# The last group's rows go through all experts, with gates, instead of through the lists

**Trace summary.** The page is one execution under the profiler, slowest core; times in us unless marked ns, Lnnn a source line. Parts: engine busy times, 40 slices in busy tenths (PEclk is TensorE's granted clock), DMA queues, the critical chain, the costliest instruction groups (busy, mean ns, idle before and its releaser), DMA issues.

```text
span 421.8 us, 10022 instructions
## 1 busy us (share of the span) xinstructions
PE 305.2 (72%) x3288; PEld 215.4 (51%) x3288; DVE 249.1 (59%) x758; ACT 227.0 (54%) x531; POOL 220.1 (52%) x332
## 2 busy tenths in 40 slices
PE   2749889999998999999999994221099899882000
PEld 1325566666665666665565553211088788662000
DVE  1414547768796795887879865637236556442072
ACT  3336688887986877868867624020066566550000
POOL 6883101233318637358266485876317777777400
PEclk9999999999999998999999895555579999998555
DMA  3499989997976959857855010101124444331166
GB/s 103 139 240 235 257 195 280 245 327 179 258 220 162 287 152 231 232 133 214 214 163 155 2 43 10 30 25 33 42 66 106 100 113 105 100 94 33 26 245 195
DMA packets 61667, 63.16 MB, mean 150 GB/s; under 512 B 9793, under 2 KB 58437, under 8 KB 61617
## 3 DMA queue, kind: packets, MB, share of 16 engines
q1 hardware_dynamic: 52844, 52.98, 47.5%
q0 software_dynamic: 5120, 6.69, 5.3%
q10 hardware_dynamic: 3652, 2.86, 2.1%
HBM read 40.00 MB, written 23.40 MB: 150 GB/s over the span
## 4 chain that ended last, share of the span: by engine, by line
PE 29%; POOL 27%; issue 22%; DMA 11%; DVE 4%; ACT 2%; SPq 2%; ACTq 1%; POOLq 0%; DVEq 0%
POOL z_list L1222 15%; PE ps L603 5%; PE ps L615 5%; PE ps L508 4%; PE ps L448 4%; DMA z_in<-z_list 3%; DMA k_blk<-y_list 3%; PE ps L489 2%; POOL ln L1189 2%; POOL y_list L1266 2%; PE ps L595 2%; POOL ln L1197 2%; PE ps L492 2%; POOL x_all L1229 1%; DMA z_list<-rows_out,row_at 1%
## 5 line engine op out<-in xcount | busy, mean ns | idle before, releaser
L823 DVE TENSOR_REDUCE maxima<-ps 100x4 fp32r<-100x400 f32 x128 | 72.7, 568 | 62.2 <-PE ps L448 60.8
L678 ACT ACTIVATE probs<-ps 100x400 f32<-100x400 f32 x128 | 64.6, 504 | 42.6 <-PE ps L492 41.2
L1222 POOL DMA_INDIRECT z_list<-rows_out,row_at x64 | 64.9, 1013 | 21.1 <-issue 17.6
L448 PE MATMUL ps<-k_blk,q_rows 128*100 128x400 f32 x128 | 57.7, 451 | 11.5 <-DMA q_rows<-q_split 6.6
L672 ACT COPY ps<-causal 100x400 f32<-100x400 f32 x126 | 63.5, 504 | 4.2 <-DVE maxima L823 4.1
L1241 POOL TENSOR_TENSOR attn_t<-nd,r_den 128x200 f32<-128x200 f32 x16 | 9.8, 610 | 76.7 <-DVE r_den L841 76.7
L508 PE MATMUL ps<-probs,v_all 100*32 100x100 f32 x1024 | 49.6, 266 | 0.0
L489 PE MATMUL ps<-shifts,picks 116*100 116x400 f32 x128 | 48.6, 379 | 1.0 <-issue 1.0
L508 PE MATMUL ps<-probs,den_mask 100*32 100x100 f32 x1024 | 46.7, 255 | 0.0
L492 PE MATMUL ps<-q_blk,k_rows 128*100 128x400 f32 x128 | 45.4, 355 | 0.0
L757 ACT ACTIVATE z_cols<-ps,cols 128x256 f32<-128x256 f32 x32 | 18.0, 564 | 47.7 <-PE ps L595 47.7
(11 more groups left out here) (181 smaller groups left out, 551.0 us busy)
## 6 DMA issues: line engine op xcount, KB each, us to landing
k_split<-k_part SPq DMA_DIRECT2D x32, 200.0 KB, 3.9
q_split<-q_part SPq DMA_DIRECT2D x32, 200.0 KB, 3.2
k_blk<-k_split SPq DMA_DIRECT2D x64, 100.0 KB, 3.4
q_rows<-q_split SPq DMA_DIRECT2D x16, 400.0 KB, 4.5
k_rows<-k_split SPq DMA_DIRECT2D x16, 400.0 KB, 4.1
q_blk<-q_split SPq DMA_DIRECT2D x64, 100.0 KB, 3.9
z_in<-z_list SPq DMA_DIRECT2D x32, 132.0 KB
x_all<-in_x SPq DMA_DIRECT2D x8, 200.0 KB
```

Source lines behind the costliest of these rows:

```text
L448: nc.tensor.matmul(bank, q_rows[:, n, b * T:(b + 1) * T], k_blk[:, n, :, b * T:(b + 1) * T], start=False, stop=True, skip_group_check=True ...
L678: nc.scalar.activation(probs[:, s % 4].rearrange("p j t -> p (j t)"), ps[0:T, BANK_ST + s % 2, 0:NT], ACT.Exp).then_inc(exped, 1)
L823: nc.vector.tensor_reduce(maxima[:, N % 2, at:at + HS], ps[0:T, BANK_S + s % 2, 0:NT].rearrange("p (j t) -> p j t", j=HS), AX_X, ALU.max). ...
L1222: pool.indirect_dma_start(z_list, bass.IndirectOffsetOnAxis(row_at[:, BG * k + b:BG * k + b + 1], 0), rows_out[:, g % 2, k, b], None).then ...
```

**Timings so far.**

| what | value |
|---|---|
| time, median of 3 (lowest, highest) | 426.39 us (423.31, 427.9) |
| profiled execution: its own time | 423.42 us |
| profiled execution: its span | 421.8 us |
| PE busy | 305.2 us (72%) |
| DVE busy | 249.1 us (59%) |
| ACT busy | 227.0 us (54%) |
| POOL busy | 220.1 us (52%) |
| chain that ended last | PE 29%, POOL 27%, issue 22%, DMA 11% |

**Computes.**

```python
z = _layernorm(x, ln_g, ln_b)
logits = jnp.einsum('bth,he->bte', z, rW) + rb
probs = jax.nn.softmax(logits, axis=-1)
topv, topi = jax.lax.top_k(probs, 2)
mask = jnp.sum(jax.nn.one_hot(topi, 8, dtype=probs.dtype) * topv[..., None], axis=-2)
w = mask / jnp.maximum(jnp.sum(mask, axis=-1, keepdims=True), 1e-08)
hid = jax.nn.gelu(jnp.einsum('bth,ehf->btef', z, W1) + b1, approximate=False)
outs = jnp.einsum('btef,efh->bteh', hid, W2) + b2
return x + jnp.sum(outs * w[..., None], axis=2)
```

**Change tried.** The rows of the last group aren't listed. `LISTED` holds the other seven groups; the number of tiles becomes (2 * 2800 + 8 * 255) // 256 = 29 (before: (2 * 3200 + 8 * 255) // 256 = 32). The table of tiles is made in slot 142, before the last group's routing is done. All eight experts work on the last group's 400 rows: their hidden layers (16 products) before the first tile, their results in turn, one expert in every third step of the tiles, and DVE adds each result to x with a gate, zero for experts that a row didn't choose. A last step adds the biases. The bank of the turned rows is now one, both hidden halves of a tile share a bank and a signal, and the last group is stored by itself. The code of the table is moved into `make_table` and is otherwise the same.

```diff
...
-    SECOND_LAST = {"x2 stats": 128, "x2 var": 129, "scalars": 129, "zn 0": 131, "zn 1": 132, "residual 0": 132,
-                   "residual 1": 133, "zT": 133, "twice": 134, "logits": 134, "shift": 134, "exp": 134,
-                   "weights": 135, "first": 136, "second": 137, "weigh": 138, "place": 139, "placed": 139,
-                   "list": 140}
+    SECOND_LAST = {"x2 stats": 128, "x2 var": 129, "scalars": 129, "zn 0": 133, "zn 1": 133, "zT": 134,
+                   "twice": 135, "logits": 135, "shift": 135, "exp": 135, "weights": 135, "first": 136,
+                   "second": 137, "weigh": 138, "place": 138, "placed": 138, "list": 139, "residual 0": 136,
+                   "residual 1": 136}
     LAST = {"sums 0": 134, "den 0": 134, "den 1": 135, "norm 0": 135, "sums 1": 136, "den 2": 136, "den 3": 136,
             "norm 1": 136, "O": 137, "x2": 137, "x2 stats": 137, "x2 var": 137, "scalars": 138, "zn 0": 140,
             "zn 1": 140, "zT": 141, "logits": 142, "shift": 142, "exp": 142, "weights": 143, "first": 143,
-            "second": 144, "weigh": 144, "twice": 145, "place": 145, "placed": 145, "residual 0": 146,
-            "residual 1": 146, "list": 146}
-    LAST_SLOT = LAST["list"] + BG
+            "second": 144, "weigh": 144, "residual 0": 146, "residual 1": 146}
+    TOTAL_AT, TABLE_AT = 142, 142
+    LAST_SLOT = 146
+    LISTED = range(G - 1)
...
+        if g == G - 1 and what in ("twice", "place", "placed", "list"):
+            return LAST_SLOT + 1
...
-        for g in range(G):
+        for g in LISTED:
...
-    TURNS.append((LAST_SLOT, "total", 0))
+        if s == TOTAL_AT:
+            TURNS.append((s, "total", 0))
...
-    PER_EXPERT = (TOK + TILE - 1) // TILE
-    TILES = (2 * TOK + NE * (TILE - 1)) // TILE
+    LIST_TOK = len(LISTED) * NT
+    PER_EXPERT = (LIST_TOK + TILE - 1) // TILE
+    TILES = (2 * LIST_TOK + NE * (TILE - 1)) // TILE
...
+        nd_room = nd[:].rearrange("p h b c t -> p (h b c t)")
+        hid_dense = ([v_all[:, n * NT:(n + 1) * NT] for n in range(10)] + [nd_room[:, 0:NT], nd_room[:, NT:2 * NT]] +
+                     [c_t[:], xn_t[:], attn_t[:], r_den[:].rearrange("p b t -> p (b t)")])
+        weight_of, gates = sb("weight_of", [T, 2, BG]), sb("gates", [T, BG, NE])
+        gates_t = sb("gates_t", [NE, NT])
+        b2_rows = sb("b2_rows", [NE, C])
...
-        BANK_Z, BANK_HID, BANK_Y = 0, 2, 6
+        BANK_Z, BANK_DENSE_Y, BANK_HID, BANK_DENSE, BANK_Y = 0, 1, 2, 4, 6
...
+        def steps_with(i):
+            k = (i + 2) // 3
+            return [k] if (i + 2) % 3 == 0 and 0 <= k <= NE + 1 else []
...
-                sp.wait_ge(listed[p], G // 2 * 2 * BG * 16)
+                sp.wait_ge(listed[p], len(LISTED[p::2]) * 2 * BG * 16)
...
-            for g in range(G):
+            sp.wait_ge(dense_summed, 1)
+            sp.dma_start(out[LAST_ROWS].rearrange("b t c -> t b c"), x_all[:, LAST_ROWS]).then_inc(last_stored, 16)
+            for g in LISTED:
                 load_back(sp, g, 0)
-            for g in range(1, G, 2):
+            for g in LISTED[1::2]:
...
-                wait(pe, z_copied, i - 1)
+                wait(pe, z_copied, i)
                 for h in range(HALVES):
-                    last = nc.tensor.transpose(ps[:, BANK_Z + i % 2, h * C:(h + 1) * C], z_in[i % ZBUF][:, h, 0:C], ident[:])
+                    last = nc.tensor.transpose(ps[:, BANK_Z, h * C:(h + 1) * C], z_in[i % ZBUF][:, h, 0:C], ident[:])
                 last.then_inc(z_turned, 1)
 
             def hidden(i):
                 pe.wait_ge(z_copied, i + 1)
                 pe.wait_ge(w_copied, i + 1)
-                wait(pe, gelu_done, (i - 1) * FC)
+                wait(pe, gelu_done, i - 1)
                 for f in range(FC):
-                    nc.tensor.matmul(ps[:, BANK_HID + i % 2 * FC + f, 0:TILE], w_now[i % 3][:, f * C:(f + 1) * C],
-                                     z_cols[i % 2][:], start=True, stop=True).then_inc(hid_filled, 1)
+                    last = nc.tensor.matmul(ps[:, BANK_HID + i % 2, f * TILE:(f + 1) * TILE],
+                                            w_now[i % 3][:, f * C:(f + 1) * C], z_cols[i % 2][:],
+                                            start=True, stop=True)
+                last.then_inc(hid_filled, 1)
 
             def back(i):
                 if i == 0:
                     pe.wait_ge(tiles_known, 1)
-                    pe.wait_ge(late_loaded, LATE_LOADS)
                 e = nc.tensor.value_load(tile_expert[0:1, i:i + 1], min_val=0, max_val=NE - 1)
-                pe.wait_ge(gelu_done, (i + 1) * FC)
+                pe.wait_ge(gelu_done, i + 1)
                 wait(pe, y_summed, i - 1)
                 for h in range(HALVES):
                     for f in range(FC):
...
+            def dense_hidden(e):
+                for f in range(FC):
+                    wait(pe, dense_gelu, (e - 1) * FC + f + 1)
+                    nc.tensor.matmul(ps[:, BANK_DENSE + f, 0:NT], experts_w[:, e, f * C:(f + 1) * C], z_t[:],
+                                     start=True, stop=True).then_inc(dense_filled, 1)
+            def dense_results(e):
+                pe.wait_ge(dense_gelu, (e + 1) * FC)
+                wait(pe, dense_added, e)
+                for b in range(BG):
+                    for f in range(FC):
+                        last = nc.tensor.matmul(ps[0:T, BANK_DENSE_Y, b * C:(b + 1) * C],
+                                                hid_dense[FC * e + f][:, b * T:(b + 1) * T],
+                                                experts_w[:, e, W1_COLS + f * C:W1_COLS + (f + 1) * C],
+                                                start=(f == 0), stop=(f == FC - 1))
+                last.then_inc(dense_y, 1)
+            def turn_gates():
+                pe.wait_ge(dense_added, NE)
+                for b in range(BG):
+                    last = nc.tensor.transpose(ps[0:NE, BANK_DENSE_Y, b * T:(b + 1) * T], gates[:, b],
+                                               ident[0:T, 0:T])
+                last.then_inc(gates_turned, 1)
+            def sum_biases():
+                pe.wait_ge(gates_copied, 1)
+                for b in range(BG):
+                    last = nc.tensor.matmul(ps[0:T, BANK_DENSE_Y, b * C:(b + 1) * C], gates_t[:, b * T:(b + 1) * T],
+                                            b2_rows[:], start=True, stop=True)
+                last.then_inc(biases_ready, 1)
+            pe.wait_ge(late_loaded, LATE_LOADS)
+            pe.wait_ge(nd_copied, 2 * G)
+            for e in range(NE):
+                dense_hidden(e)
+            for i in range(-3, TILES):
+                if 0 <= i + 2 < TILES:
                     turn_rows(i + 2)
                 if 0 <= i + 1 < TILES:
                     hidden(i + 1)
                 if i >= 0:
                     back(i)
+                for k in steps_with(i):
+                    if k < NE:
+                        dense_results(k)
+                    if k == NE:
+                        turn_gates()
+                    if k == NE + 1:
+                        sum_biases()
...
-                wait(act, hid_filled, (i - 1) * FC)
-                nc.scalar.activation(z_cols[i % 2][:], ps[:, BANK_Z + i % 2, 0:TILE], ACT.Identity,
+                wait(act, hid_filled, i - 1)
+                nc.scalar.activation(z_cols[i % 2][:], ps[:, BANK_Z, 0:TILE], ACT.Identity,
                                      bias=cols[:, 4:5], scale=cols[:, 3:4]).then_inc(z_copied, 1)
 
             def gelu(i):
                 wait(act, y_filled, i - 1)
                 act.wait_ge(w_copied, i + 1)
+                act.wait_ge(hid_filled, i + 1)
                 for f in range(FC):
-                    act.wait_ge(hid_filled, i * FC + (f + 1))
-                    nc.scalar.activation(hid[i % 2][:, f], ps[:, BANK_HID + i % 2 * FC + f, 0:TILE], ACT.Gelu,
-                                         bias=w_now[i % 3][:, HF + f:HF + f + 1]
-                                         ).then_inc(gelu_done, 1)
-            for i in range(-2, TILES):
-                if i + 2 < TILES:
+                    last = nc.scalar.activation(hid[i % 2][:, f], ps[:, BANK_HID + i % 2, f * TILE:(f + 1) * TILE],
+                                                ACT.Gelu, bias=w_now[i % 3][:, HF + f:HF + f + 1])
+                last.then_inc(gelu_done, 1)
+            def dense_gelus(e):
+                for f in range(FC):
+                    act.wait_ge(dense_filled, e * FC + f + 1)
+                    nc.scalar.activation(hid_dense[FC * e + f], ps[:, BANK_DENSE + f, 0:NT], ACT.Gelu,
+                                         bias=experts_w[:, e, HF + f:HF + f + 1]).then_inc(dense_gelu, 1)
+            for e in range(NE):
+                dense_gelus(e)
+            for i in range(-3, TILES):
+                if 0 <= i + 2 < TILES:
                     to_columns(i + 2)
                 if 0 <= i + 1 < TILES:
                     gelu(i + 1)
-            for g in range(G):
```

(119 more changed lines are left out.)

12 lines of the change are left out of this document (3 added, 9 removed).

**Predicted.** The prediction took Pool's chain of two scatters per tile to set the end; 10 us of earlier start, 7.7 us of scatters and 3 us of tail made 426.4 - 20.7 = 405.7 us. It predicted 405 us, range 398 to 413.

**Effect.** New time over old: 0.9495, so faster.

| kernel | median us (lowest, highest) | ratio to before, 95% interval |
|---|---|---|
| before, four runs together with after | 424.85 (422.68, 427.9) | |
| after, four runs | 403.73 (402.44, 404.57) | 0.9495 (0.9423 to 0.9568) |

The profiled execution took 404.57 us by its own time; its span is 402.8 us, 19.0 us shorter than before.

The account below looks back on a forecast made before the run.

Parts of the forecast that it names:

- Pool's scatters set the end: Last stage: two Pool scatters per tile every 1.29 us until 395.67 us, without a gap behind PE and DVE.
- Eight listings and their landing leave the path: Before the tiles: last remaining listing lands at about 289.2 us; first tile on PE near 297 us, not 306.72, 10 us earlier.
- DVE, with the table and the routing one behind the other: Start of the tiles: DVE does last group's routing, then the table (7.4 us more), is free at about 296 us.
- The dense hidden layer fits into the wait before the first tile: PE before the first tile: 16 products of 400 columns, about 0.6 us each, estimated from 0.40 us for 256.
- Three tiles fewer, six scatters, 7.7 us: Expert stage: 29 tiles in place of 32, so six scatters fewer on Pool, 7.7 us gained.
- The tail falls by an eighth, 3 us: After the last scatter: one group of eight leaves the 24.0 us of loading back and adding up, 3 us gained.
- Dense results among the tiles: PE within the tiles: about 8 us of dense results, costing perhaps a microsecond where PE leads Pool.
- The way to a slower kernel: Tiles: one bank and one signal make PE, ACT and DVE run in turn; slower by over 1% given 0.03.
- the 2.4 us a tile: Tiles: the time per tile that the slower-kernel case set against its 3.5 us in turn.
- the 432 us: Whole kernel: the time forecast if PE, ACT and DVE run in turn, 3.5 us for each tile.
- All three terms: Whole kernel: earlier start 10 us, six scatters fewer 7.7 us, shorter tail 3 us; sum 20.7 us.

**Why the prediction was right.**

The main cause of the gain: Pool's scatters of the expert results, two for each tile, bound the last stage in both kernels. The change let them start 9.6 us earlier and left 58 in place of 64, 7.1 us less; the tail behind them became 2.3 us shorter. The sum is the 19.0 us by which the span fell, from 421.8 to 402.8 us; the median fell from 424.85 to 403.73 us.

- *Pool's scatters set the end.* Right, and shown. With three quarters of the dense results of seven experts left out, 9.2 us of work on PE within the tiles, the time stayed at 403.6 us; with 14 small copies given to Pool it rose to 418.38 us, and the scatters took 1.10 us longer for each copy. In the kernel before, no scatter started more than 0.31 us after the one before it had ended. PE's 10.00 us of busy time in windows of 10 us, and its being the largest share of the chain (37%, Pool 25%), would mislead here: within the tiles the chain of waits runs mostly over PE up to 363.84 us, and over Pool only from 364.91 us on.
- *Eight listings and their landing leave the path, the first tile is 10 us earlier.* Right in size for the first scatter (9.62 us), with a wrong reading beneath. The row of the chain before at 306.72 us, taken as the first tile's arrival on PE, is the second tile's; the first came at 305.38 us and now at 297.08 us, 8.3 us earlier. From there to the start of its hidden layer it is 0.4 us longer now, since the first dense results (1.77 us) stand in between. The other 1.7 us come from what wasn't predicted: the dense layers keep PE at work until the tiles start, so that the granted clock is 1.00 in place of 0.50 and a tile's hidden layer takes 1.03 us in place of 1.91 us. With eight listings put back in front of the tiles the kernel took 417.82 us, 14.1 us more, while scatters and tail kept their lengths: the start passes on to the end.
- *DVE, with the table and the routing one behind the other, is free at about 296 us and holds the start.* The time was right, 296.04 us; that DVE holds the start was not, as the next step shows. That the first tile still came at 297.08 us, where about 297 us had been forecast, is luck: something else held it until then.
- *The dense hidden layer fits into the wait before the first tile, 16 products of about 0.6 us.* The size was wrong. It took 14.55 us, not 9.6, ended at 297.25 us, and so held the first tile 1.2 us longer than DVE. A product of 400 columns takes 0.67 us at the full clock (its two records start 0.33 or 0.34 us apart), which is near 0.6 us, though the estimate took the mean of one record for a product that has two. What was left out is larger: the first four products took 4.8 us, as the granted clock was 0.50 at first, and then each two products take 1.61 us, not 1.34, because they run in step with their two gelus on ACT. With seven of the eight dense hidden layers left out the first scatter came 2.5 us sooner after the logits of the last group.
- *Three tiles fewer, six scatters, 7.7 us.* Nearly right: 7.1 us, since the mean interval rose from 1.289 to 1.300 us; two of the scatters waited 0.50 and 0.21 us longer than the usual 0.30 us. With three spare tiles put back the scatters took 7.63 us longer.
- *The tail falls by an eighth, 3 us.* It fell by 2.3 us. The landing of the last scatter and of the first loads, 6.3 us until the first adding, doesn't shrink with the number of groups.
- *Dense results among the tiles, 8 us on PE, cost about a microsecond.* They take 14.0 us (eight times 1.75). Among the scatters they cost next to nothing: three quarters of seven of them taken away gave 0.27 us. At the start they cost something: with every dense step one round later the first scatter came 1.1 us sooner after the logits, which the median of 403.85 us doesn't show.
- *The way to a slower kernel, PE, ACT and DVE in turn for 3.5 us a tile,* didn't happen: a tile without dense work takes PE 1.97 us (0.22 + 0.86 + 0.89) with no gap, one bank and one signal notwithstanding. No row shows the 2.4 us a tile to which the 3.5 us were compared; the 432 us come out with the 2.58 us of two scatters.

The total came within 2 us of 405 us partly by luck. The start's slips, a wrong row and an unpredicted gain from the clock, nearly cancelled. All three terms were somewhat too large, 20.7 us in sum where the traces show 19.0 us. The medians lie 21.1 us apart, 2.1 us more than the traces, because of which executions were profiled: before one of 423.42 us, below the median of 424.85 us, and after one of 404.57 us, above the median of 403.73 us. What makes the executions of one kernel differ is not shown; one difference that the traces have is the moment at which attention ends (the last group's logits come between 280.0 and 285.7 us).

**What to carry to other kernels.**

Look for the engine whose row of equal intervals ends last, even when another is busier and has the larger share of the chain: give it a little more work, and take some from the other, and the time tells which one counts. Then look how near the other is: here three tiles and one dense step take PE 7.68 us and Pool about 7.7 us, so that, by these numbers, more dense work for each tile would have made PE the slower of the two; no run tried it. Work that is too irregular to gather at the end of a stage can be cheaper done densely, if an engine would wait there anyway: here the hidden layers of eight experts on 400 rows cost about 2.5 us at the start and their first results about 1 us, and they saved eight listings on the path and six scatters. When a first tile is taken from a chain of waits, look at the engine's timeline too; a chain can begin at the second.

**What the hardware showed.**

- An indirect transfer of 128 rows costs Pool 0.97 or 0.98 us (the median of the kernel after and of the kernel before; the longest took 1.22 us) and 0.30 us until the next one, as much with PE 10.00 us busy in 10 us as with PE 1.88 us busy. In the kernel after it lands 2.4 us after its issue in the median (2.1 to 4.0 us). The Trainium skill ("Perfetto Trace Analysis", "DMA Instruction — SWDGE (GPSIMD)") says that the profiled end of such an instruction is when its descriptors have been generated, not when the data has moved; the trace agrees, since the last scatter starts at 378.96 us and ends at 379.93 us, and in the chain its landing takes 2.12 us from that start, to 381.08 us.
- A small compute instruction between indirect transfers costs Pool more than its busy time: 0.64 us of copy lengthened the interval by 1.10 us, as 0.77 us instead of 0.30 us of idle time stood before the next transfer. The edit also waits for the copy's end, so how much of this is the wait is open.
- PE's granted clock fell to 0.50 in the wait before the tiles and was still there when PE started again (0.50 from 301 to 309 us after 12.1 us of waiting with the listings put back, 0.50 from 292 to 296 us after 6.9 us with most dense hidden layers left out). The first dense results then took about twice as long as at 1.00: 3.41 us in the chain of waits in place of 1.77 us, and 3.60 us in the timeline in place of 1.92 us. The two levels are 1.2 and 2.4 GHz. The Trainium skill ("TensorE: Matmul & The Clock Gate", "What's actually happening") says that the throttled state is the default and activity releases it; the trace agrees, as the kernel after, with PE at work from 282.7 us on, has 0.50 from 282.7 to 284.7 us and 1.00 from 290 to 300 us.
